# Edge sums with the one-hot tile stationary, two groups of edges in the two column halves of the array, and transposes that turn the sums back

### What is the reference?

```python
def _L0_gnn_ref(x, edge_src, edge_dst, edge_weight, eps, w1, b1, w2, b2):
    N = 3125
    msgs = edge_weight[:, None] * x[edge_src]
    agg = jax.ops.segment_sum(msgs, edge_dst, num_segments=N)
    h = (1.0 + eps[0]) * x + agg
    h = jax.nn.relu(h @ w1 + b1)
    return h @ w2 + b2
xn = _layernorm(x, axis=-1)
x = x + gnn(xn) + mix(xn)
x = x + ffn(_layernorm(x, axis=-1))   # 8 experts, top 2, 256 -> 512 -> 256
```

### What does the change do?

Two groups form a round, and the lists name 52 rounds in place of 104 groups. In a round the one-hot tile is the stationary operand and the message rows, 256 wide, move; the first group writes PSUM partitions 0 to 63, the second 64 to 127, and their matmuls alternate. ScalarE copies the 128 x 256 sums to SBUF, TensorE turns them back with two transposes one round later (`settle`), and VectorE adds the two windows to `aggT`. The ring holds two rounds, as many bytes as before; GpSimd issues the eight gathers of round n + 2 when TensorE has finished round n. The one-hot tiles are as many as before, in twice the buffer.

```diff
-RING = 4
+PAIR = 2
+NR = NG // PAIR
+RT = PAIR * G
+RING = 2
...
-        ring = sb("ring", [P, RING * G * D])
+        ring = sb("ring", [P, RING * RT * D])
...
-        onehot = sb("onehot", [LANES, 2 * G, W])
+        onehot = sb("onehot", [LANES, 2 * RT, W])
+        agg_rows = sb("agg_rows", [P, 2, D])
...
+        def rounds(items, settled):
+
+            out = []
+            for item in items:
+                if item[0] == "group":
+                    n, half = divmod(item[1], PAIR)
+                    if half + 1 < PAIR:
+                        continue
+                    out.append(("round", n))
+                    if n - 1 > settled:
+                        out.append(("settle", n - 1))
+                        settled = n - 1
+                    continue
+                if item[0] == "z" and settled < READY[item[1]] // PAIR - 1:
+                    settled = READY[item[1]] // PAIR - 1
+                    out.append(("settle", settled))
+                out.append(item)
+            return out
+
+        R0 = G0 // PAIR
+        PREFIX = rounds(PREFIX, -1)
+        EARLY = rounds(EARLY, R0 - 2) + [("settle", NR - 1)]
+        turns = (NR - RING - R0) // RING
+        LATE += [("rounds", R0, 0, turns)]
+        for n in range(R0 + RING * turns, NR):
+            LATE += [("round", n), ("settle", n - 1)]
+        LATE += [("settle", NR - 1), ("residual",)]
...
-                    pool.wait_ge(group_psum, num(q, k) - RING + 1)
+                    pool.wait_ge(group_psum, round_no(q, k) - RING + 1)
...
+                for j in range(RT):
+                    pool.indirect_dma_start(out=msg[:, r * RT + j, :], out_offset=None, in_=xn_rows,
...
+            def round_(q, k):
+                n = round_no(q, k)
+                act.wait_ge(group_psum, n + 1)
+                wait_from(act, turned_psum, n - 1)
+                act.activation(agg_rows[:, k % 2, :], bank[6 + k % 2][:, 0:D], ACT.Copy).then_inc(agg_rows_ready, 1)
+
...
+                t = round_no(q, k) * RT
+                for j in range(RT):
+                    ins = dve.tensor_scalar(onehot[:, k % 2 * RT + j, :], iotaP[0:LANES, 0:W], rel_flat[:, bass.ds(t + j, 1)],
+                                            wt[:, bass.ds(t + j, 1)], ALU.is_equal, ALU.mult)
                 ins.then_inc(onehot_ready, 1)
 
-            def group(q, k):
-                g = num(q, k)
+            def round_(q, k):
+                dve.wait_ge(group_psum, round_no(q, k) + 1)
+                if not isinstance(q, int) or k + 2 < NR:
+                    onehots(q, k + 2)
+
+            def settle(q, k):
+                n = round_no(q, k)
                 if k == 0:
                     dve.wait_ge(xnT_ready, len(PAIRS))
-                dve.wait_ge(group_psum, g + 1)
-                if not isinstance(q, int) or k + 2 < NG:
-                    onehots(q, k + 2)
-                base = dve.value_load(basei[0:1, bass.ds(g, 1)], min_val=0, max_val=N - 1)
-                wait_from(dve, group_added, g)
-                window = aggT[:, :, bass.ds(base, W)]
-                dve.tensor_tensor(window, window, bank[6 + k % 2][:, :].rearrange("p (c n) -> p c n", c=KC)[:, :, 0:W],
-                                  ALU.add).then_inc(group_added, 1)
+                bases = [dve.value_load(basei[0:1, bass.ds(n * PAIR + h, 1)], min_val=0, max_val=N - 1) for h in range(PAIR)]
+                turned = bank[6 + k % 2][:, D:2 * D].rearrange("p (c h n) -> p c h n", c=KC, h=PAIR)
+                dve.wait_ge(turned_psum, n + 1)
+                for h in range(PAIR):
+                    wait_from(dve, group_added, n * PAIR + h)
+                    window = aggT[:, :, bass.ds(bases[h], W)]
+                    dve.tensor_tensor(window, window, turned[:, :, h, :], ALU.add).then_inc(group_added, 1)
 
...
-            def group(q, k):
-
-                g, r, b = num(q, k), k % RING, k % 2
-                pe.wait_ge(msg_in[r], (q + k // RING + 1) * (16 * G))
-                wait_from(pe, group_added, g - 1)
-                pe.wait_ge(onehot_ready, g + 1)
+            def round_(q, k):
+
+                n, r, b = round_no(q, k), k % RING, k % 2
+                pe.wait_ge(msg_in[r], (q + k // RING + 1) * (16 * RT))
+                wait_from(pe, group_added, (n - 1) * PAIR)
+                pe.wait_ge(onehot_ready, n + 1)
+                for j in range(G):
+                    for h in range(PAIR):
+                        ins = pe.matmul(bank[6 + b][h * W:(h + 1) * W, 0:D], onehot[:, b * RT + h * G + j, :], msg[:, r * RT + h * G + j, :],
+                                        start=(j == 0), stop=(j == G - 1))
+                ins.then_inc(group_psum, 1)
+
+            def settle(q, k):
+                pe.wait_ge(agg_rows_ready, round_no(q, k) + 1)
                 for c in range(KC):
-                    for j in range(G):
-                        ins = pe.matmul(bank[6 + b][:, c * 256:c * 256 + W], msg[:, r * G + j, c * P:(c + 1) * P],
-                                        onehot[:, b * G + j, :], start=(j == 0), stop=(j == G - 1))
-                ins.then_inc(group_psum, 1)
+                    ins = pe.transpose(bank[6 + k % 2][:, D + c * P:D + (c + 1) * P], agg_rows[:, k % 2, c * P:(c + 1) * P], ident[:])
+                ins.then_inc(turned_psum, 1)
 
```

More of the change, by code:

```diff
@@ L47 @@
 MTT = T0[NCH]
-READY = tuple(NG * (b0 + nb) // NB + 2 for b0, nb in CHUNKS[:-1])
+READY = tuple(-(-(NG * (b0 + nb) // NB + 2) // PAIR) * PAIR for b0, nb in CHUNKS[:-1])
 LN_EPS = 1e-5
@@ L127, in build @@
         flagi = sb("flagi", [1, 2], I32)
-        idxr = sb("idxr", [LANES, RING * G], I32)
+        idxr = sb("idxr", [LANES, RING * RT], I32)
         relq = sb("relq", [LANES, G])
@@ L244, in build @@
         group_psum = sem("group_psum")
+        agg_rows_ready = sem("agg_rows_ready")
+        turned_psum = sem("turned_psum")
         group_added = sem("group_added")
@@ L281, in build @@
         y_stored = [sem(f"y_stored{s}") for s in range(2)]
-        yback_in = [sem(f"yback_in{s}") for s in range(RING * G // 2)]
+        yback_in = [sem(f"yback_in{s}") for s in range(RING * RT // 2)]
         res_ready = sem("res_ready")
@@ L318, in build @@
         MIX_LOADS, GNN_LOADS, FFN_LOADS = 9, 3, 6
-        FR = RING * G // 2
+        FR = RING * RT // 2
         PREFIX = []
@@ L404, in build @@
                     at += 1
-        turns = (NG - RING - G0) // S4
-        LATE += [("groups", G0, 0, turns)] + [("group", g) for g in range(G0 + S4 * turns, NG)] + [("residual",)]
+        def rounds(items, settled):
[23 more added lines that the diff above has]
+        LATE += [("settle", NR - 1), ("residual",)]
         for c in range(NCH - 1):
@@ L440, in run @@
             for kind, *a in items:
-                if kind in ("groups", "tiles"):
-                    g0, i0, turns = a
+                if kind == "tiles":
+                    _, i0, turns = a
                     with eng.Fori(0, turns) as q:
                         for k in range(S4):
[L445 to L450, removed]
+                            do["tile"](q, i0 + k)
+                elif kind == "rounds":
+                    r0, _, turns = a
+                    with eng.Fori(0, turns) as q:
+                        for k in range(r0, r0 + RING):
+                            for step in ("round", "settle"):
+                                if step in do:
+                                    do[step](q, k if step == "round" else k - 1)
+                elif kind in ("round", "settle", "tile"):
+                    if kind in do:
+                        do[kind](0, a[0])
                 elif kind in do:
@@ L473, in num, with round_no @@
             return q * S4 + k
+        def round_no(q, k):
+            return q * RING + k
         def if_used(eng, q, k, do, leave):
@@ L561, in back @@
                     sp.dma_start(out_t[p0:p1, t // BT, t % BT, :], xres[p0:p1, t, :]).then_inc(out_stored, 16)
-            run_all(sp, {"group": lambda q, k: None, "route": route, "weights": weights, "tile": tile, "back": back})
+            run_all(sp, {"route": route, "weights": weights, "tile": tile, "back": back})
             sp.wait_ge(out_stored, NT * 32)
@@ L609, in at @@
                     def at(j):
-                        return srct[:, k * G + j:k * G + j + 1]
+                        return srct[:, k * RT + j:k * RT + j + 1]
                 else:
-                    pool.tensor_copy(idxr[:, r * G:(r + 1) * G], srct[:, bass.ds(num(q, k) * G, G)]).then_inc(idx_taken, 1)
-                    pool.wait_ge(idx_taken, num(q, k) - (G0 + RING) + 1)
+                    pool.tensor_copy(idxr[:, r * RT:(r + 1) * RT], srct[:, bass.ds(round_no(q, k) * RT, RT)]).then_inc(idx_taken, 1)
+                    pool.wait_ge(idx_taken, round_no(q, k) - (R0 + RING) + 1)
                     pool.sem_inc(turn, 1)
                     def at(j):
-                        return idxr[:, r * G + j:r * G + j + 1]
```

(47 more changed lines are left out.)

### What did one profiled run look like?

How to read it: one execution, slowest core, us unless ns; L and a number is a source line. 1 busy time by engine, 2 the same in 40 slices (tenths; PEclk the granted TensorE clock), 3 DMA queues, 4 the chain that set the end, 5 groups by cost and what they waited for, 6 DMA issues and landing times.

```text
span 881.6 us, 14988 instructions
## 1 busy us (share of the span) xinstructions
PE 711.5 (81%) x4295; PEld 642.5 (73%) x4296; DVE 365.2 (41%) x1354; ACT 186.6 (21%) x480; POOL 527.9 (60%) x576
## 2 busy tenths in 40 slices
PE   2799998976798986789998679999668998729960
PEld 2567897776787885788878678888668897618950
DVE  5512274355233346333326523344642332444544
ACT  2641000010112143012124011123301123513320
POOL 1066777766777754677764477775557730027764
PEclk9997689875699996589999569999657998859985
DMA  8372383345566534556744456753455651238974
GB/s 223 102 212 78 108 296 105 108 125 167 156 196 201 171 89 124 185 167 214 222 116 119 147 170 179 225 178 93 131 174 156 198 177 43 61 102 274 306 222 129
DMA packets 71817, 142.10 MB, mean 161 GB/s; under 512 B 13957, under 2 KB 33601, under 8 KB 71593
## 3 DMA queue, kind: packets, MB, share of 16 engines
q0 software_dynamic: 26448, 72.26, 28.8%
q1 hardware_dynamic: 32888, 57.53, 20.3%
q10 hardware_dynamic: 12384, 11.15, 3.7%
HBM read 120.14 MB, written 20.74 MB: 160 GB/s over the span
## 4 chain that ended last, share of the span: by engine, by line
PE 52%; POOL 16%; issue 13%; DMA 8%; DVE 6%; ACT 3%; SPq 0%; DVEq 0%; POOLq 0%; ACTq 0%
PE bank L1255 16%; POOL ring L619 14%; PE bank L1404 12%; PE bank L1391 9%; DMA ue<-u_rows,tok_all 5%; PE bank L1289 3%; PE bank L1297 3%; PE bank L1181 2%; POOL ue L650 2%; PE bank L1378 2%; PE bank L1184 1%; PE bank L1324 1%; DMA ring<-xn_rows,srct 1%; PE bank L1304 1%; PE bank L1315 1%
## 5 line engine op out<-in xcount | busy, mean ns | idle before, releaser
L619 POOL DMA_INDIRECT ring<-xn_rows,srct x416 | 395.8, 952 | 232.8 <-issue 126.4
L1255 PEld LDWEIGHTS bank<-onehot,ring 128*128 128x128 f32 x1664 | 254.3, 239 | 10.7 <-DMA ring<-xn_rows,srct 5.1
L1255 PE MATMUL bank<-onehot,ring 128*128 128x64 f32 x1664 | 254.2, 321 | 4.2 <-DMA ring<-xn_rows,srct 4.2
L905 DVE TENSOR_SCALAR onehot<-iotaP,rel,wt 128x64 f32<-128x64 f32 x416 | 105.1, 330 | 193.1 <-PE bank L1255 192.9
L796 ACT ACTIVATE hT<-bank,b1T 128x128 f32<-128x128 f32 x340 | 97.2, 368 | 398.9 <-PE bank L1391 363.0
L1404 PE MATMUL bank<-w2e,hT 128*128 x568 | 146.7, 404 | 18.3 <-issue 13.5
L1391 PE MATMUL bank<-xfTe,shared 128*128 128x128 f32 x1136 | 152.9, 292 | 2.4 <-DVE xfTe L1096 1.8
L1391 PEld LDWEIGHTS bank<-xfTe,shared 128*128 128x128 f32 x1136 | 144.4, 205 | 4.7 <-DVE xfTe L1096 2.9
L1404 PEld LDWEIGHTS bank<-w2e,hT 128*128 128x128 f32 x568 | 108.3, 201 | 39.2 <-issue 25.8
L650 POOL DMA_INDIRECT ue<-u_rows,tok_all x85 | 80.4, 946 | 92.5 <-DVE tok_all L1082 35.8
L1096 DVE TENSOR_SCALAR xfTe<-bank,gammaT,betaT 128x128 f32<-128x128 f32 x170 | 61.8, 404 | 114.0 <-PE bank L1378 114.0
(11 more groups left out here) (175 smaller groups left out, 469.6 us busy)
## 6 DMA issues: line engine op xcount, KB each, us to landing
shared<-in_W SPq DMA_DIRECT2D x71, 512.0 KB, 4.4
y_rows<-ye ACTq DMA_DIRECT2D x85, 128.0 KB
ring<-xn_rows,srct POOLq DMA_INDIRECT x416
w2e<-in_W SPq DMA_DIRECT2D x1, 4096.0 KB, 18.3
xres<-in_x SPq DMA_DIRECT2D x5, 560.0 KB
xn_rows<-shared SPq DMA_DIRECT2D x5, 560.0 KB
u_rows<-shared SPq DMA_DIRECT2D x5, 560.0 KB
out<-xres SPq DMA_DIRECT2D x25, 112.0 KB
```

The costliest lines, as they stand in the source:

```text
L619: pool.indirect_dma_start(out=msg[:, r * G + j, :], out_offset=None, in_=xn_rows, in_offset=bass.IndirectOffsetOnAxis(ap=at(j), axis=0)).t ...
L905: ins = dve.tensor_scalar(onehot[:, k % 2 * G + j, :], iotaP[0:LANES, 0:W], rel_flat[:, bass.ds(g * G + j, 1)], wt[:, bass.ds(g * G + j, 1 ...
L1255: ins = pe.matmul(bank[6 + b][:, c * 256:c * 256 + W], msg[:, r * G + j, c * P:(c + 1) * P], onehot[:, b * G + j, :], start=(j == 0), stop ...
```

### How long did it take before?

| | kernel before |
|---|---|
| time, median of 3 runs | 881.99 us |
| profiled execution: its time / its span | 883.44 us / 881.6 us |
| PE (TensorE matmul) busy | 711.5 us, 81% |
| POOL (GpSimd) busy | 527.9 us, 60% |
| DVE (VectorE) busy | 365.2 us, 41% |
| ACT (ScalarE) busy | 186.6 us, 21% |
| granted TensorE clock, mean | 0.829 of full speed |
| chain that ended last | PE 52%, POOL 16%, issue 13%, DMA 8%, DVE 6% |

### Did it help?

The kernel now needs 3.8% more time.

The changed kernel takes 916.09 us (median of 4 runs, 913.65 to 917.69); the kernel before stood at 882.6 us over 4 runs. The ratio is 1.0376, 95% interval 1.0325 to 1.0428: slower by 33.5 us, where 36 us of gain were forecast.

The account below looks back on a forecast made before the run. GpSimd's gathers were taken as the floor, its 66 us of waiting for TensorE's edge sums as the cap on gain. 66 less 20 for coarser waits and 10 for tails: 36 us off 882, or 846 us, range 820 to 874.

Parts of the forecast that it names:

- Do the column halves overlap?: Edge sums on TensorE: 832 new matmul records cost 215 us one after another, 107 us side by side; good but incomplete overlap likelier.
- TensorE gives up about 100 us: Edge stage: TensorE's work falls by 125 us with overlap, 17 us without; about 100 us taken, more than GpSimd's waiting.
- Coarser rounds cost 20 us, later steps 10: Off the 66 us of possible gain: 20 us for coarser ring waits, 10 us for steps between sums and node updates.
- GpSimd's 66.4 us of waiting shrink when TensorE gets faster: GpSimd's waits for edge sums to free the ring, 66.4 us, cap the gain; part goes away, waits around routing stay.
- Copies, transposes and later additions cost 10 us over five chunks: Between an edge sum and its node update, copy, transposes and two additions add a few us per chunk, 10 us taken.
- The way named for the other side: Halves run serially with array-switch costs, TensorE gains nothing, lead and tails cost 10 to 30 us: 897 us; slower 0.11.
- the shorter lead: GpSimd's lead over TensorE in the ring: about one round, 10 us, where it had three groups, 15 us.
- the tails: Copy, transposes and two additions between a sum and the waiting node update, a few us at each of five chunks.

### Why was the prediction wrong?

The cause of the outcome is the coarser hand-over between GpSimd and TensorE, in rounds of eight gathers and two groups; the new matmuls by themselves gained, 41 us with rounds and 4 us with single groups. Putting GpSimd's gathers in eights, on the otherwise untouched kernel before, took it from 881.4 to 907.2 us, 26 of some 34 us lost. In the changed kernel, undoing GpSimd's side of it (a ring of three rounds, and four and four gathers with a token gather between) took 916.1 us back to 880.3 us, with the new matmuls and the paired sums left in place.

The loss is made while TensorE stands in routing. There GpSimd runs out of free slots: in the first four routings its waits for sums went from 34.8 to 78.1 us, and it issued 76 ring gathers where the kernel before issued 101. The 25 others fell into the stretches between the routings, expert tiles and edge groups in turn, where GpSimd hardly waits, and at 1.25 us each that is an estimate of 31 us, where the stretches measured 31.4 us more. With a third round and the split gathers it issued 98 in the routings.

The ladder, one step at a time:

| kernel | us | step |
|---|---|---|
| before | 881.4 | |
| + gathers in eights | 907.2 | +26 |
| + sums, lists and additions by pairs, old matmuls | 956.7 | +49 |
| + new matmuls, copies, transposes (the changed kernel) | 916.1 | -41 |

**Do the column halves overlap? Forecast: largely. Right.** The 832 records took 136.2 us, 164 ns each with the stretches at a low clock in it. In the stretch at a granted clock of 0.91 a round of 16 records took 1.95 us, 122 ns each, while the second layer's records with as many columns moving took 1.89 us for 8, 236 ns each:

```profile
409.97 1.95 PE L1304 MATMUL bank<-ring,onehot 128*64 128x256 f32 x16
418.26 1.89 PE L1459 MATMUL bank<-w2e,hT 128*128 x8
```

No run has the new records all in one half, so that it is the alternation that halves their price is argued from these two. The Trainium skill, "TensorEngine Tiling (Array Packing)", section "Theoretical Speedup", gives up to 2x where the tile's small dimension is at most 64; by that rule, the trace agrees, 236/122 = 1.93.

**TensorE gives up about 100 us. About right.** Its busy time fell by 75 us between the two kernels, and by 96 us where only the matmuls differ (732.7 to 636.4, both with rounds). The 104 transposes took 26.0 us against 22 forecast.

**Coarser rounds cost 20 us, later steps 10. Wrong in size, and this is the step that failed.** The forecast set 66 us of waiting that a faster TensorE could give back against 30 us for the coarser unit. The ladder has 41 us against 26 + 49 = 75 us. I had taken the coarser waits as a part of the 66 us that would stay, those around routing above all, so that even at their worst they could only eat the gain. They made new waits instead, and made them in routing: gathers in eights alone cost 26 us net with the matmuls untouched, and GpSimd's waits for sums went from 66.4 to 91.6 us; with the sums paired too they were 136.0 us, and the new matmuls brought them down to 96.2 us, up to 14.8 us at a time. With two rounds in the ring, GpSimd has at most one round to fetch while the other waits to be summed; where TensorE stands in routing it runs out of free slots. A third round in the changed kernel brought these waits to 63.6 us and the time down by 17 us.

**GpSimd's 66.4 us of waiting shrink when TensorE gets faster. Right only where pairing had made them long.** With rounds, 96 us less of TensorE's busy time gave 41 us. With single groups the new form took the edge sums from 254.2 to 141.8 us, but turning them for every group took 82.3 us, 33 us less in all; GpSimd then still waited 63.8 us for sums, and the kernel took 877.07 us, 4 us less. Much of that waiting isn't the length of a sum: 34.8 of the 66.4 us lie in the first four routings of the kernel before. TensorE works its list in order and hasn't come to the sum, because in routing it waits for VectorE (32.0 us for the token lists). That this is what keeps the waits long is argued from the lists, not isolated. How much a cut of 100 us would give with single groups no run here shows.

**What the forecast did not have: a token gather stands behind the longer burst.** It counted the token gathers as GpSimd's work, 75 us, but not what it costs when they come late. An expert tile's row gather is issued in order behind the edge gathers. Each takes 1.25 us of GpSimd (0.95, and 0.30 to the next), so behind eight in a row it stands 10 us back. TensorE's waits for token rows rose from 31.7 to 80.7 us. Not all of that is the burst: gathers in eights alone brought them to 48.7 us, rounds with the old matmuls to 40.0 us, and only with the new matmuls were they 80.7 us. The rest is TensorE, done sooner, waiting for rows that come no sooner. With the gathers by four and four and a token gather between, these waits were 56.6 us and the time came down by 21 us with two rounds in the ring (916.1 to 894.7; GpSimd's waits for sums fell too, from 96.2 to 78.0 us) and by 19 us with three (898.9 to 880.3).

**Copies, transposes and later additions cost 10 us over five chunks. Right in size as a wait, but it does not need the copies and transposes.** TensorE's waits for VectorE's last addition ahead of the node updates are 11.4 us, five times, and don't show in the kernel before. With the rounds kept and the old matmuls put back, so without copies and transposes, they were 12.7 us; with single groups and the new form, so with copies and turns but one addition at a time, 4.8 us. What these waits cost in time was not isolated.

**The way named for the other side was not the way it went.** It had the halves run one after another, and 897 us. The halves overlapped; the shorter lead, which stood in the same sentence at 10 to 30 us with the tails, was enough without them.

Open: the 49 us that pairing cost beyond the gathers, with the old matmuls, and with them the gain that is still missing at 880.3 us. That step holds sums at half as many places in TensorE's list, additions that wait for the pair, one-hot tiles built and messages awaited by eight, and chunks that wait for up to one more group. Which of them carries it was not separated. The traces of the two kernels, with gathers in eights and with rounds and old matmuls, say where it lies: 25 us in the four stretches of tiles, 16 us in the five routings, 6 us ahead of the first, 3 us behind the last. The lists in rounds put four groups into each of the first four routings where five stood, and GpSimd issued 75 ring gathers there, not 92. Of the 17 others 13 fell into the stretches, an estimate of 13 x 1.25 = 16 us of the 25. TensorE's busy time is 22 us longer besides (732.7 against 711.1 us), at a lower mean of the granted clock (0.808 against 0.830).

### What carries over to other kernels?

A change that doubles the unit of hand-over must be priced on every queue that carries it, as a cost of its own and not as a part of the gain that stays away: how far the producer can run ahead with the slots that are left, and what else stands in line behind the longer burst. Where engines work fixed lists in order, a wait "for the matmul" can be a wait for its place in the list, which a faster matmul doesn't move. If cheaper matmuls need a bigger unit, let only the matmuls have it: issue the transfers in the old portions, between the other transfers, and add a slot.

### What did the runs show of the hardware?

A matmul with few columns moving was no cheaper than one with 128, which looks like the price of its load (argued, not isolated). In the kernel before, one right after the other at 378.7 and 380.4 us, 16 records with 64 columns moving took 1.90 us and 16 with 128 took 2.00 us, 119 and 125 ns each. Over the whole kernel it was 153 ns with 64 columns and 135 ns (152.9/1136) with 128, and 198 ns (82.3/416) with 64 where the sums were turned group by group, in runs of four records; these means also mix the two clock levels. With 64 columns stationary the load's median was 138 ns, with 128 it was 192 ns.

Waiting costs twice. Changed kernel, by stretches (busy us and records of PE, PEld, DVE, ACT, POOL; then the granted clock, DMA share, GB/s):

```profile
376.00:390.00 14.00, 3.39 (x19) 1.96 (x20) 2.90 (x13) 0.38 (x1) 9.98 (x11) 0.57 0.57 184
390.00:404.00 14.00, 7.76 (x40) 4.98 (x40) 3.83 (x14) 1.52 (x5) 10.65 (x12) 0.74 0.48 144
405.00:425.00 20.00, 19.05 (x126) 15.69 (x124) 8.18 (x29) 4.81 (x17) 15.13 (x17) 0.91 0.66 199
```

In the first, TensorE was idle for three quarters of the time, and the granted clock averaged 0.57, so nearly all of it at the lower level, 1.2 GHz; in the last, busy 19 of 20 us, it was mostly at 2.4. The round right behind the 9.8 us of idle took 3.68 us, the ones in the last stretch 1.95 us.
